# Loading layer 1's weights second, moving layer 2's variance and two weight roundings from ScalarE to VectorE, and new instruction orders in a four-layer graph network

## The edit

Layer 1's query/key weights are loaded directly behind layer 0's, ahead of `adjT` of pair 0 and `wv0`. Layer 2's sum of squares on ScalarE goes; VectorE takes the variance by bn_stats and bn_aggr (steps `stats2`, `aggr2`), and GpSimd makes the reciprocal deviation from that. The high parts of layer 3's two weights are copied by VectorE and no longer by ScalarE. All four lists of steps are new; here only their starts, and the part of VectorE's list around layer 2.

```diff
 "tensor":
-    fill_a.1 turn0.0 m0 gather0.0 fill_b.1 fill_c.1 project0_a.0 vecs m1 project0_b.0 gather0.1 turn0.1 turn_w.0
-    turn0.2 turn0.3 gather0.2 gather0.3 project0_a.1 project0_b.1 project0_b.2 turn_w.1 project0_b.3
+    fill_a.1 fill_b.1 turn0.0 fill_c.1 m0 m1 gather0.0 vecs project0_a.0 project0_b.0 gather0.1 turn0.1 turn0.2
+    turn0.3 turn_w.0 gather0.2 gather0.3 project0_a.1 project0_b.1 project0_b.2 turn_w.1 project0_b.3
...
 "vector":
-    stats0.0 var0.0 has.0 lo0.0 binv.0 lo_wv0 lo_m0 stats0.1 w0_a.0 var0.1 stats0.2 var0.2 stats0.3 var0.3
+    stats0.0 var0.0 lo0.0 has.0 binv.0 lo_m0 lo_wv0 stats0.1 var0.1 stats0.2 out_vecs var0.2 stats0.3 var0.3
...
+    binv.2 binv.3 soft.3 x1.3 var1.2 lo1.1 r1.0 var1.3 shift1.2 hi_w31 p1.0 shift1.3 v1.0 deg.0 deg.1 lo1.2
+    lo1.3 x2.0 stats2.0 r1.1 out_bw2 p1.1 v1.1 r1.2 p1.2 v1.2 lo2.0 aggr2.0 x2.1 x2.2 stats2.1 stats2.2 lo2.1
+    aggr2.1 s2.0 r1.3 deg.2 p1.3 v1.3 aggr2.2 s2.1 lo2.2 x2.3 a2.0 stats2.3 s2.2 a2.1 aggr2.3 x3.0 lo2.3 var3.0
...
 "gpsimd":
-    lo_wv1 rstd1.1 lo_w2 full1.0 scaled.2 scaled.3 rstd1.2 rstd1.3 full1.1 gamma full1.2 full1.3 rstd2.0 lo_w32
-    rstd2.1 rstd2.2 rstd2.3 rstd3.0 rstd3.1 lo_w31 xb.0 xb.1 xb.2 rstd3.2 sqsum.0 rstd3.3 xbh.0 rstd_h_b.0 xbh.1
+    beta rstd1.1 full1.0 scaled.2 scaled.3 rstd1.2 rstd1.3 full1.1 gamma full1.2 full1.3 lo_w2 rstd2.0 lo_w31
+    rstd2.1 rstd2.2 rstd2.3 rstd3.0 rstd3.1 xb.0 xb.1 xb.2 lo_w32 rstd3.2 sqsum.0 xbh.0 xbh.1 rstd3.3 xb.3
...
 sync:
     sp.dma_start(raw[0][:, :], wqk0_in).then_inc(s_wqk0, 16)
+    sp.dma_start(raw[1][:, :], wqk1_in).then_inc(s_wqk1, 16)
     adjT_pair(0)
     sp.dma_start(wv0[:, :, :], wv0_in).then_inc(s_wv0, 16)
-    sp.dma_start(raw[1][:, :], wqk1_in).then_inc(s_wqk1, 16)
...
 gpsimd:
-def rstd_of_sums(l, g):
+def rstd_of_variances(l, g):
     pool.wait_ge(s_consts, HALF)
-    pool.wait_ge(s_sumsq[l], g + 1)
-    gp.tensor_scalar(var[g][:, :], sumsq[g][:, :], 1.0 / D, EPS * D * D, ALU.mult, ALU.add).then_inc(s_var[l], 1)
+    pool.wait_ge(s_aggr[l], g + 1)
+    gp.tensor_scalar(var[g][:, :], mv[g][:, :, 1], float(D * D), EPS * D * D, ALU.mult, ALU.add).then_inc(s_var[l], 1)
...
 scalar:
-if step == "hi_w31":
-    high("w31", w31, s_w31, 16)
-if step == "hi_w32":
-    act.wait_ge(s_centred, 1)
-    sc.activation(w32_p[0][:, :, 0:D], gamma_w32, ACT.Copy).then_inc(s_hi_of["w32"], 1)
...
-for l in (1, 2, 3):
+for l in (1, 3):
     if step == f"sq{l}":
         sum_squares(l, g)
...
 vector:
+if step == "hi_w32":
+    dve.wait_ge(s_centred, 1)
+    v.tensor_copy(w32_p[0][:, :, 0:D], gamma_w32).then_inc(s_hi_of["w32"], 1)
+if step == "hi_w31":
+    dve.wait_ge(s_w31, 16)
+    v.tensor_copy(w31_p[0][:, :, :], w31).then_inc(s_hi_of["w31"], 1)
+if step == "stats2":
+    for b in range(PAIR):
+        dve.wait_ge(s_X[2], 2 * g + b + 1)
+        last = v.bn_stats(stats[g][:, b, :], X[2][g][:, b, :])
+    last.then_inc(s_stats[2], 1)
+if step == "aggr2":
+    dve.wait_ge(s_stats[2], g + 1)
+    v.memset(dve_scratch[:, g:g + 1], 0.0)
+    for b in range(PAIR):
+        last = v.bn_aggr(mv[g][:, b, :], stats[g][:, b, :])
+    last.then_inc(s_aggr[2], 1)
```

More of the change, by code:

```diff
@@ L23 @@
     "tensor": """
-        fill_a.1 turn0.0 m0 gather0.0 fill_b.1 fill_c.1 project0_a.0 vecs m1 project0_b.0 gather0.1 turn0.1 turn_w.0
-        turn0.2 turn0.3 gather0.2 gather0.3 project0_a.1 project0_b.1 project0_b.2 turn_w.1 project0_b.3
[L26 to L32, removed]
+        fill_a.1 fill_b.1 turn0.0 fill_c.1 m0 m1 gather0.0 vecs project0_a.0 project0_b.0 gather0.1 turn0.1 turn0.2
+        turn0.3 turn_w.0 gather0.2 gather0.3 project0_a.1 project0_b.1 project0_b.2 turn_w.1 project0_b.3
+        project0_a.2 project0_a.3 turn1.0 turn_w.2 gram.0 gram.1 turn_w.3 mix1.0 values1a.0 values1b.0 turn1.1
+        gram.2 scores1.0 gram.3 values1a.1 mix1.1 turn1.2 average1.0 turn1.3 scores1.1 values1b.1 mix1.2 bw2
+        values1a.2 values1b.2 scores1.2 turn2.0 mix1.3 average1.1 average1.2 values1a.3 values1b.3 turn2.1 hidden2.0
+        scores1.3 turn_s.0 turn2.2 hidden2.1 average1.3 turn_s.1 hidden2.2 average2.0 turn_s.2 turn2.3 average2.1
+        hidden2.3 turn_D.0 turn_D.1 turn_s.3 average2.2 gather.0 gather.1 turn_D.2 first_0.0 first_1.0 first_1.1
+        average2.3 first_0.1 second_a.0 gather.2 turn_sq.0 turn_D.3 second_b.0 first_0.2 first_1.2 gather.3
+        second_a.1 turn_sq.1 first_1.3 first_0.3 second_b.1 second_b.2 turn_sq.2 second_a.2 second_a.3 turn_sq.3
         second_b.3 scatter_a.0 scatter_a.1 scatter_a.2 scatter_b.0 scatter_b.1 scatter_b.2 scatter_a.3 scatter_b.3
@@ new lines @@
+        w0_b.0 w0_a.0 lo_m1 wmax.0 lo0.1 lo0.2 lo0.3 has.1 binv.1 soft.0 x1.0 w0_a.1 w0_b.1 wa var1.0 wmax.1 asum
+        shift1.0 soft.1 x1.1 w0_b.2 w0_a.2 w0_b.3 w0_a.3 wmax.2 lo1.0 var1.1 wmax.3 has.2 has.3 soft.2 shift1.1 x1.2
+        binv.2 binv.3 soft.3 x1.3 var1.2 lo1.1 r1.0 var1.3 shift1.2 hi_w31 p1.0 shift1.3 v1.0 deg.0 deg.1 lo1.2
+        lo1.3 x2.0 stats2.0 r1.1 out_bw2 p1.1 v1.1 r1.2 p1.2 v1.2 lo2.0 aggr2.0 x2.1 x2.2 stats2.1 stats2.2 lo2.1
+        aggr2.1 s2.0 r1.3 deg.2 p1.3 v1.3 aggr2.2 s2.1 lo2.2 x2.3 a2.0 stats2.3 s2.2 a2.1 aggr2.3 x3.0 lo2.3 var3.0
@@ L46 @@
+        x3.1 a2.2 shift3.0 s2.3 var3.1 scaleG.0 scaleG.1 shift3.1 x3.2 lo3.0 hi_w32 scaleG.2 var3.2 lo3.1 a2.3 deg.3
+        lo_h_0.0 lo_h_1.0 shift3.2 x3.3 var_h_a.0 lo3.2 scaleG.3 var3.3 shift3.3 lo_h_0.1 lo_h_1.1 lo3.3 var_h_b.0
+        var_h_a.1 lo_h_0.2 lo_h_1.2 var_h_b.1 z_a.0 z_a.1 lo_h_1.3 lo_h_0.3 var_h_b.2 var_h_a.2 z_b.0 z_b.1
+        var_h_a.3 z_a.2 z_b.2 z_a.3 var_h_b.3 out_a.0 out_a.1 out_a.2 out_b.0 z_b.3 out_b.1 out_b.2 out_a.3 out_b.3
     """,
     "scalar": """
-        norm0.0 hi0.0 hi_wv0 hi_m0 gathered0.0 norm0.1 hi_m1 norm0.2 norm0.3 gathered0.1 hi0.1 hi0.2 hi0.3 exp0.0
@@ L49 @@
[L49 to L53, removed]
@@ L54 @@
-        square_1.0 relu_0.1 relu_1.1 sq3.3 hi3.2 hi_h_0.1 square_1.1 square_0.1 norm3.3 hi_h_1.1 relu_0.2 hi3.3
-        relu_1.2 square_1.2 square_0.2 hi_h_1.2 hi_h_0.2 relu_0.3 relu_1.3 square_1.3 hi_h_1.3 square_0.3 hi_h_0.3
+        norm0.0 hi0.0 hi_m0 hi_wv0 gathered0.0 hi_m1 norm0.1 norm0.2 norm0.3 gathered0.1 hi0.1 hi0.2 hi0.3 exp0.0
+        hi_wv1 gathered0.2 gathered0.3 sq1.0 exp0.1 norm1.0 sq1.1 hi1.0 gram_out.0 exp0.2 exp0.3 u1.0 norm1.1 sq1.2
+        hi1.1 sq1.3 gram_out.1 exp1.0 norm1.2 norm1.3 u1.1 hi1.2 hi1.3 gram_out.2 norm2.0 u1.2 hi_w2 gram_out.3
@@ new lines @@
+        exp1.1 exp1.2 hi2.0 u1.3 norm2.1 hi2.1 norm2.2 exp1.3 hi2.2 tanh2.0 leaky.0 y2.0 exp2.0 tanh2.1 leaky.1 y2.1
+        exp2.1 norm2.3 tanh2.2 hi2.3 sq3.0 leaky.2 y2.2 exp2.2 sq3.1 norm3.0 tanh2.3 norm3.1 hi3.0 sq3.2 leaky.3
+        y2.3 hi3.1 exp2.3 relu_0.0 hi_h_0.0 relu_1.0 square_0.0 hi_h_1.0 square_1.0 relu_1.1 norm3.2 relu_0.1
+        hi_h_1.1 hi3.2 sq3.3 square_0.1 hi_h_0.1 square_1.1 norm3.3 hi3.3 relu_0.2 relu_1.2 hi_h_0.2 square_0.2
+        hi_h_1.2 relu_1.3 square_1.2 square_1.3 relu_0.3 hi_h_1.3 square_0.3 hi_h_0.3
@@ L56 @@
     """,
     "gpsimd": """
-        rstd0.0 masked.0 scaled.0 bqk rstd0.1 masked.1 rstd0.2 masked.2 rstd0.3 masked.3 rstd1.0 beta scaled.1
-        lo_wv1 rstd1.1 lo_w2 full1.0 scaled.2 scaled.3 rstd1.2 rstd1.3 full1.1 gamma full1.2 full1.3 rstd2.0 lo_w32
-        rstd2.1 rstd2.2 rstd2.3 rstd3.0 rstd3.1 lo_w31 xb.0 xb.1 xb.2 rstd3.2 sqsum.0 rstd3.3 xbh.0 rstd_h_b.0 xbh.1
-        sqsum.1 xb.3 rstd_h_a.0 rstd_h_a.1 sqsum.2 xbh.2 xbh.3 sqsum.3 rstd_h_b.1 rstd_h_b.2 rstd_h_a.2 rstd_h_a.3
-        rstd_h_b.3
+        rstd0.0 masked.0 bqk scaled.0 rstd0.1 masked.1 rstd0.2 masked.2 rstd0.3 masked.3 lo_wv1 scaled.1 rstd1.0
@@ L63 @@
+        beta rstd1.1 full1.0 scaled.2 scaled.3 rstd1.2 rstd1.3 full1.1 gamma full1.2 full1.3 lo_w2 rstd2.0 lo_w31
+        rstd2.1 rstd2.2 rstd2.3 rstd3.0 rstd3.1 xb.0 xb.1 xb.2 lo_w32 rstd3.2 sqsum.0 xbh.0 xbh.1 rstd3.3 xb.3
+        sqsum.1 xbh.2 xbh.3 rstd_h_a.0 rstd_h_a.1 rstd_h_b.0 sqsum.2 sqsum.3 rstd_h_b.1 rstd_h_b.2 rstd_h_a.2
+        rstd_h_a.3 rstd_h_b.3
     """,
@@ L217, in build @@
         s_stats0, s_aggr0, s_shift0 = sem("s_stats0"), sem("s_aggr0"), sem("s_shift0")
-        s_sumsq = {i: sem(f"s_sumsq{i}") for i in (1, 2, 3)}
+        s_stats, s_aggr = ({i: sem(f"s_{n}{i}") for i in (2,)} for n in ("stats", "aggr"))
+        s_sumsq = {i: sem(f"s_sumsq{i}") for i in (1, 3)}
         s_var, s_rstd = ([sem(f"s_{n}{i}") for i in range(4)] for n in ("var", "rstd"))
@@ L397, in _ @@
                 if step == "rstd2":
-                    rstd_of_sums(2, g)
+                    rstd_of_variances(2, g)
                 for b in range(PAIR):
@@ L421, in high @@
                 sc.activation(name_parts[name][0][:, :, :], src, ACT.Copy).then_inc(s_hi_of[name], 1)
-            name_parts = {"m0": m0_p, "wv0": wv0_p, "wv1": wv1_p, "w2": w2_p, "w31": w31_p}
+            name_parts = {"m0": m0_p, "wv0": wv0_p, "wv1": wv1_p, "w2": w2_p}
             def normalise(l, g):
```

## The program it belongs to

```python
h = max(layernorm(x), 0)
# layer 0: a softmax over nodes scales the values
q, k = split(h @ Wqk);  w = mask * sum(q * (adj @ (k * mask)), -1) / 16
x = x + softmax(w)[:, None] * (h @ Wv)
h = max(layernorm(x), 0)
# layer 1: attention, weighted by adj
P = adj * exp((h @ Wq.T + bq) @ (h @ Wk.T + bk).T)
x = x + P / rowsum(P) @ (h @ Wv.T + bv)
h = max(layernorm(x), 0)
# layer 2: additive attention
s = h @ w @ a
A = exp(leaky(8 * tanh((s_i + s_j) / 8), 0.1)) * adj
x = x + (A / rowsum(A) * rowsum(adj)) @ h @ w
h = max(layernorm(x), 0)
# layer 3: two hypergraph convolutions (256 -> 512 -> 256) with a layernorm between
g = layernorm(relu(hconv(h, adj, W1, b1)))
x = x + h + hconv(g, adj, W2, b2)
```

## Baseline

| | value |
| --- | --- |
| median of 3 runs | 107.64 us |
| the profiled execution, its time | 107.95 us |
| the profiled execution, its span (slowest core) | 106.1 us |
| spans of the 8 cores | 104.6 to 106.1 us |
| PE busy (TensorE products) | 97.0 us, 91% |
| PEld busy (weight loads, beside PE) | 89.4 us, 84% |
| DVE busy (VectorE) | 75.1 us, 71% |
| ACT busy (ScalarE) | 76.2 us, 72% |
| POOL busy (GpSimd) | 61.7 us, 58% |

### Profiler output for the unedited kernel

The page is one execution under the profiler, slowest core; times in us unless marked ns, Lnnn a source line. Parts: engine busy times, 40 slices in busy tenths (PEclk is TensorE's granted clock), DMA queues, the critical chain, the costliest instruction groups (busy, mean ns, idle before and its releaser), DMA issues.

```text
span 106.1 us, 2263 instructions; the slowest of 8 cores (104.6 to 106.1 us)
## 1 busy us (share of the span) xinstructions
PE 97.0 (91%) x680; PEld 89.4 (84%) x680; DVE 75.1 (71%) x335; ACT 76.2 (72%) x214; POOL 61.7 (58%) x90
## 2 busy tenths in 40 slices
PE   6948999999999999999999895898999999999960
PEld 6938998988888899999999682788999999999930
DVE  0507577999899982978927989882767728578980
ACT  6144237995899999598697999989998959850000
POOL 4025428405999769997342020999135999999400
PEclk9999999999999999999999999999999999999999
DMA  1989989820000000000000000000000000000046
GB/s 57 206 245 330 303 155 294 347 103 3 0 0 3 6 0 0 0 3 0 6 0 0 0 0 0 0 0 3 6 0 3 0 0 6 0 0 0 0 155 240
DMA packets 3435, 6.57 MB, mean 62 GB/s; under 512 B 352, under 2 KB 1632, under 8 KB 3424
## 3 DMA queue, kind: packets, MB, share of 16 engines
q1 hardware_dynamic: 3424, 6.44, 20.0%
HBM read 5.39 MB, written 1.05 MB: 61 GB/s over the span
## 4 chain that ended last, share of the span: by engine, by line
PE 37%; ACT 26%; POOL 11%; DVE 9%; DMA 7%; issue 6%; DVEq 0%; SPq 0%; POOLq 0%
PE psum L828 32%; DMA raw<-in_wqk_dram 7%; ACT tT L436 6%; PE psum L824 4%; POOL squares L391 4%; POOL xb L412 3%; ACT vy L534 3%; DVE XA L626 2%; ACT squares L463 2%; ACT H L555 2%; ACT psum L449 2%; POOL squares L393 1%; DVE H L621 1%; ACT psum L540 1%; POOL rstd L402 1%
## 5 line engine op out<-in xcount | busy, mean ns | idle before, releaser
L310 POOL TENSOR_TENSOR rstd<-var,minus_half 128x2 f32<-128x2 f32 x12 | 8.3, 698 | 17.1 <-DVE var L582 10.5
L595 DVE TENSOR_TENSOR hT_lo<-psum,hT_hi 128x512 fp32r<-128x512 f32 x16 | 10.9, 689 | 7.5 <-ACT hT_hi L442 3.9
L828 PE MATMUL psum<-hT_lo,pw_hi 128*128 128x256 f32 x32 | 9.2, 286 | 0.4 <-DVE hT_lo L595 0.4
L828 PE MATMUL psum<-pw_lo,hidden_hi 128*128 128x258 f32 x32 | 9.4, 295 | 0.0
L828 PE MATMUL psum<-pw_hi,hidden_hi 128*128 128x258 f32 x32 | 9.0, 283 | 0.0
L828 PE MATMUL psum<-pw_hi,hidden_lo 128*128 128x258 f32 x32 | 9.0, 282 | 0.0
L828 PE MATMUL psum<-hT_hi,pw_lo 128*128 128x256 f32 x32 | 8.9, 279 | 0.0
L828 PE MATMUL psum<-hT_hi,pw_hi 128*128 128x256 f32 x32 | 8.9, 278 | 0.0
L429 ACT ACTIVATE H<-XB,nmr,rstd 128x256 f32<-128x256 f32 x16 | 8.5, 600 | 0.0
L828 PE MATMUL psum<-vy,eb 128*128 128x257 f32 x32 | 8.2, 383 | 0.2 <-DVE eb L792 0.2
L436 ACT ACTIVATE tT<-XB,total 128x256 f32<-128x256 f32 x16 | 8.0, 512 | 0.4 <-DVE XB L803 0.4
(11 more groups left out here) (166 smaller groups left out, 360.0 us busy)
## 6 DMA issues: line engine op xcount, KB each, us to landing
XA<-in_x_dram SPq DMA_DIRECT2D x4, 256.0 KB, 8.4
raw<-in_w_dram SPq DMA_DIRECT2D x2, 512.0 KB, 12.2
out_dram<-XA SPq DMA_DIRECT2D x3, 256.0 KB, 2.2
raw<-in_wqk_dram SPq DMA_DIRECT2D x1, 524.0 KB, 7.0
raw<-in_wqk_dram SPq DMA_DIRECT2D x1, 513.0 KB, 8.1
adjT<-in_adjT_dram SPq DMA_DIRECT2D x4, 128.0 KB, 8.4
wv<-in_wv_dram SPq DMA_DIRECT2D x2, 256.0 KB, 8.3
adj<-in_adj_dram SPq DMA_DIRECT2D x1, 512.0 KB, 11.5
```

Of the source, the lines that this page charges most:

```text
L310: gp.tensor_tensor(rstd[g][:, :], var[g][:, :], minus_half[:, :], ALU.pow).then_inc(s_rstd[l], 1)
L595: v.tensor_tensor(hT_lo[g][:, :, :, :].rearrange("p c b n -> p (c b n)"), flat(g, A), hT_hi[g][:, :, :, :].bitcast(F32).rearrange("p c b n ...
L828: last = mm(dst, a, b, start=(i == 0), stop=(i == len(terms) - 1))
```

## On the chip

Faster: a run takes 0.65% less time than it did.

The changed kernel took 107.04 us (median of 8 runs) against 107.62 us before: a ratio of 0.9935, 95% interval 0.9907 to 0.9963. It is 0.6 us faster where 2.0 us were forecast. Medians are over all runs of a kernel; the ratios and their intervals leave out the few runs in its slower state (here the one of 117.27 us).

The account below looks back on a forecast made before the run. The prediction took TensorE to bound the kernel nearly everywhere, busy 97.0 of 106.1 us. From 107.64 us it took 1.0 for the opening and 1.0 for the middle: 105.6 us, 8 in 10 between 103.9 and 107.5.

Parts of the forecast that it names:

- The fillers (products of ones that serve nothing) move into a 1.9 us wait for the weights: Opening: fillers go ahead of layer 0's weights, where TensorE idles 1.9 us; layer 1's weight product takes their place.
- All 1.34 us of fillers lay on the chain: Opening, after the first products: the fillers take 1.34 us of the chain, and all of it leaves.
- Loading layer 1's weights second costs little: Opening: pair 0's adjacency and layer 0's value weights land about 1.8 us later, mostly hidden behind the second weight product.
- The opening gains 1.0 us: Opening in sum: fillers off the chain, against the later adjacency and value weights; 1.0 us gained.
- The middle gains 1.0 us, out of 2.4 us in which TensorE waits: From 48 to 83 us, mainly over ScalarE: moving work to VectorE gains 1.0 of TensorE's 2.4 us of waits.
- VectorE as the new limit: Rival, 50 to 75 us: VectorE's added work gives TensorE 3 us of waits, 109.6 us; slower by over 0.5%: 0.10.

## Review

### Why the prediction was right in direction and wrong in size

The kernel became faster, as forecast, by 0.6 us and not by 2.0. The main cause of the small gain is the start: with six filler products moved ahead of the first weight product, TensorE begins that product 1.14 us later in the mean of the eight cores (8.54 against 7.40 us), and this takes back most of the 1.41 us that it then saves up to layer 1. With those six products dropped from the changed kernel it took 106.17 us (four runs, 105.74 to 107.76) against 107.04. The smaller part is the middle: the new order there gave back most of what the moved work gained, and 0.32 us are left of a forecast 1.0.

- **The fillers (products of ones that serve nothing) move into a 1.9 us wait for the weights: wrong, the step that failed.** That wait was read from the profiled core. It is the longest of eight: the timelines show 0.3, 1.9, 0, 0.3, 0, 0, 0 and 1.0 us, a mean of 0.4. Most cores had next to no room, because the products of ones ahead of it were themselves the limit. Nor would it have been enough to free the one core: it was the slowest, at 106.1 us, but two others were at 105.6 us, one of them with no wait at all. The three kernels with all 21 of the products ahead start the weight product at 8.54, 8.22 and 8.32 us, the five with 15 at 7.08 to 7.46: 1.0 us for six products, though the same six took 1.34 us where they stood before. Moved, they cost nearly what they did.
- **All 1.34 us of fillers lay on the chain: wrong.** They mostly filled a wait that was there anyhow, for the copies and low parts that the next projection needs. Dropped from the kernel before, they left it at 107.59 us (ratio 0.9992, 0.9956 to 1.0028), with a wait of 0.8 to 1.05 us in their place and 0.3 us gained in the trace. A chain that runs through busy work doesn't tell whether the work hides something.
- **Loading layer 1's weights second costs little: right.** The adjacency and the value weights were queued later, and TensorE did not wait for them: without the six fillers the first projection moved up by 1.1 us, as the first weight product did. What the opening does gain is the second weight product in the wait where the fillers were; from the first weight product to layer 1 the kernel with the new opening alone needs 0.87 us less than before. The whole change needs 1.41 us less there; the remaining 0.5 us come only with the lists behind the opening, which alone give nothing in that stretch (25.80 us against 25.78), and which step does it stays open.
- **The opening gains 1.0 us: wrong in sum.** The opening alone measured 107.7 us, ratio 1.0 (0.998 to 1.002): 0.82 us of later start against the 0.87 saved.
- **The middle gains 1.0 us, out of 2.4 us in which TensorE waits: the waits shrank as counted, the time did not.** Behind layer 1's first value products TensorE's waits went from 2.5 to 1.6 us in the mean of the eight cores, but the stretch to the last products got only 0.32 us shorter, and the change without its opening measured 0.9944 (0.9908 to 0.998). What failed is to take a wait that is gone for time that is won: with the waits of over 0.15 us taken out, the same products took about 0.5 us longer in the changed kernel (62.6 against 62.1 us). They took 62.7 us in the new lists with the work left on ScalarE, and 62.4 us with the move alone in the old lists; why they stand further apart is open. ScalarE lost 5 us of work, but mostly in stretches where it had idle time: on the profiled cores it went from 8.31 to 6.43 us between 50 and 60 us, and between 60 and 70 only from 10.00 to 9.91.
- **VectorE as the new limit: a real danger, and avoided here by the lists.** The prediction's worst case was that the added work on VectorE becomes the limit. The move in the old lists gave 108.47 us (1.0059 of before, 1.0019 to 1.0098), and the new lists with the work left on ScalarE 107.99 us (1.0016, 0.9985 to 1.0047). From layer 1's value products to the last ones that is +0.73 us for the move, +0.62 for the order, and -0.32 for both. Neither gains alone. The prediction priced the move by itself, and missed that its value depends on the lists. Which single swap in the lists carries this stays open.

### What to carry to other kernels

Before work is moved into a wait, read that wait on every core: the profiled core had 1.9 us of it and the eight had 0.4 in the mean. The slowest core sets the time, and a gain that only it can take ends at the next slowest. A wait that is gone is time won only if the products around it keep their pace: here 0.9 us of waits went and 0.3 us were won. Filler on the chain is not waste until it is known what ends behind it; drop it once and see whether a wait takes its place. With a fixed order on each engine, a move of work between engines and the order around it are one change: here the move alone lost 0.6%, the new lists without it won nothing (1.0016, 0.9985 to 1.0047), and together they won 0.6%.

### What the runs showed of the hardware

**TensorE's pace at the start.** The products of ones take 0.213 us a row from start to start at first and 0.112 later, with TensorE busy without a gap since 0.98 us. The pace changes within one row, at a moment of its own on each core and in each run: at 3.9 us on the earliest of 64 cores in the eight kernels, at 7.1 on the latest. So the first 30 rows took from 4.95 to 6.55 us. The granted clock reads 1.00, the 2.4 GHz level, in all of these slices. But the record of the granted clock in the traces begins only with the fast part: on each of the 64 cores its first entry, at the 2.4 GHz level, starts within 0.1 us of the change of pace, and the view shows 1.00 for the time ahead of it as well. The slow part, at about half the pace, fits the 1.2 GHz level; no entry says so. The Trainium skill, "TensorE: Matmul & The Clock Gate", section "What's actually happening", says that an array that has been idle gets every second clock pulse, and a busy one all of them. The change of pace and the start of the record agree with that. What was not expected is the spread: it moves the end of a whole core by over 1 us, since all that follows runs behind it in one chain.

**A cast of one size at two prices.** The two casts of 128x1024 on VectorE in the changed kernel (shortest, median and longest ns, then first and last start in us):

```profile
L668 DVE CAST pw_hi<-raw x1: 682/682/682, 38.4 to 38.4; 128x1024 fp32r<-128x1024 f32 x1
L665 DVE CAST pw_hi<-raw x1: 1641/1641/1641, 70.9 to 70.9; 128x1024 fp32r<-128x1024 f32 x1
```

and GpSimd beside them:

```profile
38.37 1.24 POOL L311 TENSOR_TENSOR rstd<-var,minus_half 128x2 f32<-128x2 f32 x1 [0.47 <-DVE var L577]
...
68.28 3.75 POOL L409 TENSOR_TENSOR xb<-XB,rows 128x512 f32<-128x512 f32 x3
```

In the kernel with the move alone in the old lists, the cast that is slow above stands elsewhere:

```profile
L664 DVE CAST pw_hi<-raw x1: 661/661/661, 51.2 to 51.2; 128x1024 fp32r<-128x1024 f32 x1
```
```profile
51.46 0.47 POOL L316 TENSOR_SCALAR var<-mv 128x2 f32<-128x2 f32 x1 [4.22 <-DVE mv L687]
```

The slow one began at 70.9 us, inside GpSimd's three additions (68.28 to 72.03), and ended 0.55 us behind them. In the other kernel, with no addition beside it, the same cast took 0.66 us, on every core. There GpSimd's small operation on `var`, begun after the cast, took 0.47 us, where the three others took 0.19. The Trainium skill, "SBUF — State Buffer", section "Who interferes with whom", says that a VectorE cast in a two-port mode and GpSimd share a pair of ports and that whoever issues first has it for the whole instruction, the other waiting. These two cases agree with it. The fast cast at 38.4 us does not quite: GpSimd's tiny power began 0.015 us ahead of it, and yet the power was the slow one, 1.24 us where the others take 0.70. The kernels differ in more than the place of the cast, so that the additions are the cause is likely and not shown by itself. Whether the slow cast costs time at the end is open too; ScalarE did the same copy in 1.06 us.
